# Attention projection as three products of f32r parts, the parts of x made by GpSimd

### Which function is being tuned?

```python
# x (16, 256, 512), mask (16, 512); 8 heads of 32 channels
xt = transpose(x, (0, 2, 1)); q = xt @ Wq.T          # the projection
qh = q.reshape(B, T, NH, dk).transpose(0, 2, 1, 3)   # query, key and value alike
scores = einsum('bhqd,bhkd->bhqk', qh, qh) / sqrt(dk)
logits = (scores * cmask + (1 - cmask) * -1e30) * rmask
ctx = softmax(logits) @ qh
att = transpose(ctx @ Wo.T, (0, 2, 1))
# then, on 4096 tokens of 512: a shared gated MLP and the best 2 of 8 experts
out = x + ffn(att)
```

### Which lines change?

From the third batch of each half on, the projection multiplies f32r parts: high by high, low weight by high x, high weight by low x. GpSimd makes the parts of the weights once in each half, and the parts of x one batch ahead of their use, in the columns of `xt_hi` and `xt_lo` that the batch's attention output takes later. The first two batches of a half stay float32.

```diff
+            wq_hi, wq_lo = sb(att, "wq_hi", [P, DC, D], F32R), sb(att, "wq_lo", [P, DC, D], F32R)
...
+                def split_x(bi):
+
+                    if bi == 2:
+                        for g in range(1, NG):
+                            pool.wait_ge(x_in[g], 16 * (half + 1))
+                    if bi == 2 and half > 0:
+                        pool.wait_ge(u_done, CHT * half)
+                    cols = slice(bi * D, (bi + 1) * D)
+                    at = DC * (half * (BH - 2) + bi - 2)
+                    for k in range(DC):
+                        nc.gpsimd.tensor_copy(xt_hi[:, 2 * k:2 * k + 2, cols],
+                                              acc[:, bi * DC + k, :].rearrange("p (a t) -> p a t", t=D)).then_inc(xs_ok, 1)
+                    for k in range(DC):
+                        pool.wait_ge(xs_ok, 2 * at + k + 1)
+                        nc.gpsimd.tensor_tensor(xt_lo[:, 2 * k:2 * k + 2, cols], acc[:, bi * DC + k, :].rearrange("p (a t) -> p a t", t=D),
+                                                xt_hi[:, 2 * k:2 * k + 2, cols].bitcast(F32), ALU.subtract).then_inc(xs_ok, 1)
+
+                def split_wq():
+                    nc.gpsimd.tensor_copy(wq_hi[:, :, :], wqT[:, :, :]).then_inc(wq_ok, 1)
+                    pool.wait_ge(wq_ok, 2 * half + 1)
+                    nc.gpsimd.tensor_tensor(wq_lo[:, :, :], wqT[:, :, :], wq_hi[:, :, :].bitcast(F32), ALU.subtract).then_inc(wq_ok, 1)
...
                     spread(UPB * (b - 1))
+                    bi = b - half * BH
+                    if bi == 1:
+                        split_wq()
+                    if bi < BH - 1:
+                        split_x(bi + 1)
                     bias_of(b, True)
                     spread(UPB * (b - 1) + 1)
...
+            def project_split(half, bi, c):
+                at = DC * (half * (BH - 2) + bi - 2)
+                pe.wait_ge(xs_ok, 2 * at + 2 * DC)
+                pe.wait_ge(wq_ok, 2 * half + 2)
+                w_cols, cols = slice(c * P, (c + 1) * P), slice(bi * D, (bi + 1) * D)
+                for k in range(DC):
+                    x_hi, x_lo = xt_hi[:, 2 * k:2 * k + 2, cols], xt_lo[:, 2 * k:2 * k + 2, cols]
+                    o = M_BANK[:, :].rearrange("p (a t) -> p a t", t=D)
+                    nc.tensor.matmul(o, wq_hi[:, k, w_cols], x_hi, start=(k == 0), stop=False)
+                    nc.tensor.matmul(o, wq_lo[:, k, w_cols], x_hi, start=False, stop=False)
+                    last = nc.tensor.matmul(o, wq_hi[:, k, w_cols], x_lo, start=False, stop=(k == DC - 1))
+                last.then_inc(q_done, 1)
...
-                        project(next_bi, 0)
+                        if next_bi >= 2:
+                            project_split(half, next_bi, 0)
+                        else:
+                            project(next_bi, 0)
...
-                        project(next_bi, 1)
+                        if next_bi >= 2:
+                            project_split(half, next_bi, 1)
+                        else:
+                            project(next_bi, 1)
```

More of the change, by code:

```diff
@@ L188, in adaln_ffn @@
         setup_t, setup_c, wr_split, wr_z = sem("setup_t"), sem("setup_c"), sem("wr_split"), sem("wr_z")
-        x_first = sem("x_first")
+        x_first, xs_ok, wq_ok = sem("x_first"), sem("xs_ok"), sem("wq_ok")
         x_in = [sem(f"x_in{g}") for g in range(NG)]
```

### What does the profiler show before the change?

The page is one execution under the profiler, slowest core; times in us unless marked ns, Lnnn a source line. Parts: engine busy times, 40 slices in busy tenths (PEclk is TensorE's granted clock), DMA queues, the critical chain, the costliest instruction groups (busy, mean ns, idle before and its releaser), DMA issues.

```text
span 2003.8 us, 36861 instructions
## 1 busy us (share of the span) xinstructions
PE 1947.9 (97%) x12780; PEld 1524.9 (76%) x12780; DVE 1122.8 (56%) x2309; ACT 924.8 (46%) x2034; POOL 358.0 (18%) x451
## 2 busy tenths in 40 slices
PE   7999999999999999999999999999999999999999
PEld 4666666688879999888766666667888799998887
DVE  5777777433334546534578777874333444564345
ACT  6888888421222334311168888873211233343111
POOL 3222220250000001112322222203400000011121
PEclk9999999999999999999999999999999999999999
DMA  5111200240113336412330000002301224363123
GB/s 185 44 44 45 84 2 33 84 147 29 44 39 115 121 123 207 143 42 69 126 116 7 7 12 7 2 33 102 130 29 44 70 95 150 120 215 109 33 73 126
DMA packets 87498, 160.67 MB, mean 80 GB/s; under 512 B 6713, under 2 KB 38457, under 8 KB 87346
## 3 DMA queue, kind: packets, MB, share of 16 engines
q1 hardware_dynamic: 66434, 86.44, 13.4%
q0 software_dynamic: 20640, 71.71, 10.8%
q10 hardware_dynamic: 272, 0.52, 0.1%
HBM read 101.50 MB, written 57.15 MB: 79 GB/s over the span
## 4 chain that ended last, share of the span: by engine, by line
PE 87%; ACT 6%; issue 3%; DVE 3%; DMA 0%; DVEq 0%; SPq 0%; ACTq 0%
PE bank L568 9%; PE bank L619 8%; PE bank L620 8%; PE bank L621 8%; PE bank L555 5%; PE bank L792 5%; PE bank L794 5%; PE bank L793 5%; PE bank L636 4%; PE bank L638 4%; PE bank L637 4%; PE bank L585 4%; ACT probs L892 3%; PE bank L530 3%; PE bank L811 3%
## 5 line engine op out<-in xcount | busy, mean ns | idle before, releaser
L892 ACT ACTIVATE probs<-lneg,nmax 128x512 f32<-128x512 f32 x512 | 364.7, 719 | 47.8 <-PE bank L568 39.4
L1103 DVE CUSTOM_DVE_ANT_0 lneg<-bank,bias 128x512 f32<-128x512 f32 x512 | 325.4, 685 | 48.7 <-PE bank L555 41.6
L568 PEld LDWEIGHTS bank<-ident,probs 128*128 128x128 f32 x2048 | 221.4, 141 | 102.1 <-issue 53.3
L928 ACT ACTIVATE hid<-bank 128x512 f32<-128x512 f32 x88 | 52.7, 599 | 503.2 <-PE bank L621 491.5
L568 PE MATMUL bank<-ident,probs 128*128 128x128 f32 x2048 | 281.5, 281 | 1.5 <-DVE pT L1111 1.5
L619 PE MATMUL bank<-xt_hi,gu_hi 128*128 128x512 f32 x704 | 278.4, 395 | 0.0
L621 PE MATMUL bank<-xt_hi,gu_lo 128*128 128x512 f32 x704 | 278.1, 395 | 0.0
L620 PE MATMUL bank<-xt_lo,gu_hi 128*128 128x512 f32 x704 | 278.0, 395 | 0.0
L1151 DVE TENSOR_TENSOR hid<-bank,hid 128x512 f32<-128x512 f32 x88 | 60.9, 692 | 312.8 <-PE bank L621 308.5
L792 PE MATMUL bank<-gu_hi,xe_hi 128*128 128x352 f32 x584 | 195.1, 334 | 9.7 <-issue 6.4
L1111 DVE COPY pT<-bank 128x512 f32<-128x512 f32 x256 | 164.6, 685 | 59.4 <-PE bank L568 59.4
(11 more groups left out here) (160 smaller groups left out, 3201.2 us busy)
## 6 DMA issues: line engine op xcount, KB each, us to landing
raw_gu<-in_L_ffn_We_gate_up POOLq DMA_DIRECT2D x28, 704.0 KB, 5.8
xin<-rows SPq DMA_DIRECT2D x75, 256.0 KB, 2.6
rows<-ye SPq DMA_DIRECT2D x73, 256.0 KB, 2.0
rows<-filler SPq DMA_DIRECT2D x7, 1792.0 KB, 8.4
raw_dn<-in_L_ffn_We_down POOLq DMA_DIRECT2D x14, 512.0 KB, 4.5
out<-acc SPq DMA_DIRECT2D x7, 1024.0 KB, 4.4
acc<-in_x SPq DMA_DIRECT2D x6, 1024.0 KB, 8.0
raw_gu<-in_L_ffn_Ws_gate_up SPq DMA_DIRECT2D x8, 768.0 KB, 5.3
```

Source lines behind the costliest of these rows:

```text
L568: last = nc.tensor.transpose(T_BANK[r % 2][:, k * P:(k + 1) * P], probs[:, r, k * P:(k + 1) * P], ident[:, :])
L892: nc.scalar.activation(probs[:, r, :], lneg[:, r, :], ACT.Exp, bias=nmax[:, n:n + 1], scale=-1.0, accum_out=rsum[:, n:n + 1]).then_inc(e_d ...
L1103: nc.vector.tensor_tensor_reduce(out=lneg[:, r, :], in0=S_BANK[r][:, :], in1=bias[:, s % TC, :], scale=-1.0, scalar=BIG, op0=ALU.add, op1= ...
```

### What were the times without the change?

| | |
|---|---|
| median of 3 runs | 2004.05 us |
| profiled execution, its span | 2005.41 us, 2003.8 us |
| TensorE busy | 1947.9 us (97%) |
| VectorE busy | 1122.8 us (56%) |
| ScalarE busy | 924.8 us (46%) |
| GpSimd busy | 358.0 us (18%) |
| chain that ended last | TensorE 87%, ScalarE 6%, issue 3%, VectorE 3% |
| of it the projection, line 530 | 3% |

### What was predicted before the run?

TensorE was taken to bound the attention steps: 24 calls falling from 1.81 to 1.40 us save 0.41 us each, 9.8 us in all, with GpSimd's work adding nothing, giving 1994.5 us, range 1991.0 to 1999.0.

### What happened to the run time?

Change in run time: -0.32%.

The changed kernel takes 1998.21 us, the median of 12 runs (1996.69 to 2000.19), against 2004.51 us for the kernel before in 12 runs. The ratio is 0.9968 with a 95% interval of 0.9960 to 0.9976, so the gain is 6.3 us, and by the interval between 4.8 and 8.0 us. The profiled execution took 1999.70 us with a span of 1997.8 us.

What follows compares the result with a forecast made beforehand.

Steps and rivals of the forecast that it cites:

- TensorE bounds these steps: Attention stage, where the change acts: TensorE sets the pace; one float32 projection of a channel chunk moves its next work 1.81 us.
- ScalarE has room: Right behind the projection: ScalarE stands 1.32 us for a transposed bank of TensorE, so a shorter projection brings the step earlier.
- a call turns into six products of 0.233 us: Projection: six f32r products of 512 columns replace four float32 records, 0.233 us each as in the feed-forward blocks, 1.40 us.
- an operand in two stretches costs nothing extra: Projection's moving operand: two stretches of 256 columns instead of one of 512, expected at no price.
- GpSimd's added work stays off the path: GpSimd in attention: 3.8 us more per batch, near 1.9 us per half for weights; bias and parts ready about 10 us early.
- the price of the float32 call: Projection: four float32 records cost 1.81 us, so each of 24 calls saves 0.41 us, 9.8 us in all.
- The other side: GpSimd's four operations land on the path in attention: 36 us more, 2040 us; slower had a chance of 0.04.

### Why was the prediction right on the mechanism and too high on the gain?

**The main cause.** The kernel is faster because TensorE, which sets the pace of the steps with a projection, is held 1.40 us by six f32r products where the float32 call held it 1.72 us. From the transposes ahead of the call to the products behind it 2.74 us became 2.42 us, and the 24 changed calls of 0.32 us each make 7.7 us of the 7.76 us that the two attention stages lost between the two traces. With two products more in each call the same stretch took 2.89 us and the kernel 2007.97 us, above the 2005.0 us of the kernel before, so every product there is paid for. The Trainium skill's page "FP8 and Floating Point Precision" (TensorE Precision Notes) says that true FP32 takes four passes through the array; the trace agrees: a float32 product of 512 columns took 0.86 us (half of 1.72), 0.215 us for a quarter of it, near the 0.233 us of one f32r product, so that three of these (0.70 us) take the place of four passes.

**What was right.** The prediction said that TensorE bounds these steps, that ScalarE has room, that a call turns into six products of 0.233 us, that an operand in two stretches costs nothing extra, and that GpSimd's added work stays off the path. In the traced attention all of this held. The f32r part came out at 1.40 us to the hundredth. ScalarE's wait for TensorE fell from 1.32 to 0.99 us, so it still has room. GpSimd's parts of x took 3.76 us per batch where 3.8 us were forecast, and with the parts made but the projection left in float32 the kernel took 2006.06 us against 2005.0 us (ratio 1.0005, 0.9996 to 1.0014), with the traced steps as long as before.

GpSimd also left VectorE's rows as they were: 685 ns for the bias and maximum with and without the parts, and 0.68 us for one that ran while GpSimd was subtracting (at 1243.45 us). The Trainium skill's page "SBUF — State Buffer" (Who interferes with whom) says that a VectorE instruction with at most one SBUF input, outside its two-port modes, does not contend with GpSimd; this row, with one input from PSUM and one from SBUF, agrees.

**The step that failed.** It is the size of one term, the price of the float32 call: the prediction took 1.81 us, from the start of its first record to the start of the work behind it, and so forecast 0.41 us per call and 9.8 us in all, for a time of 1994.5 us, 3.7 us less than was measured. The call cost 1.72 us. The transposes ahead of it hold back what follows by 1.02 us when no call stands between, but the call's first record starts 0.93 us after theirs (227.12 to 228.05), so 0.09 us that belong to the transposes were counted as the call's. So the rule by which the prediction read the cost of a group, from its first start to the start of what follows, does not hold at such a border. The f32r price came from a run of like products and had no such edge. The chain of waits gave 1.72 us for these very records. With it the sum is 24 times 0.32, 7.7 us, or 1996.4 us from the median of 2004.05.

**What lies between 7.7 and the measured 6.3 us** is inside the interval (4.8 to 8.0 us), and most of it can be placed. One part is TensorE's clock. In the profiled pair 1.6 us went at the entry of the second half's expert loop: TensorE stood 2.0 us, its granted clock fell to the lower level, and 12 products took 0.29 us each instead of 0.16. Either kernel meets this. Of four traces, the kernel before met it at the first entry, the changed kernel at both, and the kernels with the parts but a float32 projection and with eight products at the second only. With two float32 products of constants put into this stand, in the kernel before and in the changed one, all four entries had the full clock. The Trainium skill's page "TensorE: Matmul & The Clock Gate" (Part 1) lists the same two levels, 1.2 and 2.4 GHz.

Each run's mean granted clock is on record to 0.001, and one such step goes with some 1.7 us of the span. Runs of the same mean clock compare as follows:

| mean granted clock | kernel before, mean span | changed kernel, mean span | difference |
|---|---|---|---|
| 0.997 | 2002.6 us (14 runs) | 1995.2 us (5 runs) | 7.4 us |
| 0.996 | 2004.3 us (11 runs) | 1997.0 us (7 runs) | 7.3 us |
| 0.997, stand filled in both | 2002.7 us (7 runs) | 1995.4 us (5 runs) | 7.3 us |

So at a like clock the span lost 7.3 to 7.4 of the 7.7 us. Over all runs the mean spans are 6.9 us apart (2003.1 us in 27 runs of the kernel before, 1996.2 us in 12 of the changed one), because the changed kernel had the lower mean clock, 0.996, in 7 of 12 runs and the kernel before in 11 of 27. Whether the change brings the lower clock more often is open with so few runs. Another 0.24 us lie outside the span and go with GpSimd's parts: the time less the span is 1.64 us in the mean before and 1.88 us after. That leaves 6.6 us between the mean times, and 6.3 us between the medians. The spans before are those of the 27 runs beside the experiments; their mean time, 2004.8 us, is also that of the 12 runs beside the changed kernel.

The 0.3 to 0.4 us of the span that are missing at a like clock stay open. GpSimd's parts outside the steady attention may be their cause, which is not shown: with the parts but the float32 projection the span was 0.3 us (at 0.997) and 0.8 us (at 0.996) longer than before.

**The other side** that was named, 2040 us by GpSimd's work landing on the path through a late bias, a late x or a slower VectorE, did not come: with the parts made before it, the first bias of a batch was begun at 1244.45 us and first read by VectorE at 1255.25 us.

### What carries over to other kernels?

Price a group of matmuls by what it adds between two neighbours that stay (with it, less without it), or by the chain of waits, and not from its own first start: at the border between transposes and float32 products the start shifted by 0.09 us here, about a quarter of the 0.32 us that a call gained. Three f32r products stand in for one float32 product at 0.70 against 0.86 us when an idle engine can make the parts early; with a fourth product, eight in place of six per call, the kernel was slower than with float32 (2007.97 against 2005.0 us). One stand of TensorE and the clock behind it moved 1.6 us, a quarter of the measured gain, and the 12 runs of the kernel before spread over 6.2 us, as much as the gain. So read such a saving from the stages of the traces, and from runs of the same mean clock, before it is read from the medians.

### What did the runs show that was not expected?

- A stand of 1.9 to 2.1 us of TensorE ahead of the expert loop was followed by the lower clock in five of eight entries of the four traces without filling, and cost 1.6 us when it was; with the stand at 0.2 to 0.4 us the four entries of the two filled kernels had the full clock. All six traces met the lower clock at the start of the second attention as well, the filled ones for longer (mean granted clock from 1010 to 1030 us 0.91 without filling, 0.83 with it).
- The mean time outside the span was 1.64 us in the kernel before and 1.61 us in the filled one, and 1.87 to 1.90 us in all four kernels in which GpSimd makes the parts, also with the projection left in float32. The cause was not looked for.
